# Both halves of the product of exponentials and values at the end of an attention step, behind the second pair of maxima

## The diff under test

Of the two calls of `weigh_late` in a step, the first is moved from between the first `top` and scores 2 and 3 to the end of the step. TensorE's order becomes scores 0 and 1, side jobs, first `top`, scores 2 and 3, second `top`, both halves of `weigh`. No instruction is added or taken out, and no wait is changed.

```diff
                         if g + 1 < GROUPS:
                             top(layer, g + 1, s, 0)
-                        weigh_late(layer, g, s, 0)
                         if g >= 0:
                             score(layer, g, s, 2)
                             score(layer, g, s, 3)
                         if g + 1 < GROUPS:
                             top(layer, g + 1, s, 1)
-                        weigh_late(layer, g, s, 1)
+                        for part in range(2):
+                            weigh_late(layer, g, s, part)
                         if s == 4 and g >= 1:
                             turn_context(layer, g - 1, 1)
```

## The program it belongs to

```python
h = _layernorm(x, ln1_g, ln1_b)
q = (h @ Wq).reshape(Bb, Ss, H, Dh)      # k and v alike
scores = jnp.einsum('bqhd,bkhd->bhqk', q, k) / jnp.sqrt(jnp.float32(Dh))
attn = jax.nn.softmax(scores, axis=-1)
ctx = jnp.einsum('bhqk,bkhd->bqhd', attn, v).reshape(Bb, Ss, Dd)
```

## The kernel as it stood

| what | value |
|---|---|
| time, median of 3 runs | 1914.98 us (1910.0 to 1915.4) |
| profiled execution: time, span | 1914.12 us, 1912.2 us |
| TensorE (PE) busy | 1720.7 us, 90% |
| VectorE (DVE) busy | 1501.3 us, 79% |
| ScalarE (ACT) busy | 1397.7 us, 73% |
| GpSimd (POOL) busy | 643.3 us, 34% |
| mean granted TensorE clock | 0.962 of full |

### One profiled run, no edit

The page is one execution under the profiler, slowest core; times in us unless marked ns, Lnnn a source line. Parts: engine busy times, 40 slices in busy tenths (PEclk is TensorE's granted clock), DMA queues, the critical chain, the costliest instruction groups (busy, mean ns, idle before and its releaser), DMA issues. The chain is left out here.

```text
span 1912.2 us, 41418 instructions
## 1 busy us (share of the span) xinstructions
PE 1720.7 (90%) x15628; PEld 754.9 (39%) x15628; DVE 1501.3 (79%) x2306; ACT 1397.7 (73%) x2709; POOL 643.3 (34%) x1036
## 2 busy tenths in 40 slices
PE   3879999999999998998496799999999999998994
PEld 2322223223223235898273222232223223237894
DVE  4979999999999973544555999999999999935544
ACT  4479998998898986443234589988998998894441
POOL 4700033153243332575014600141333153243663
PEclk9889999999999999999696999999999999999997
DMA  3332232210010003675203200100100110024676
GB/s 118 129 135 77 84 116 96 99 44 20 22 43 27 15 18 122 199 247 167 88 1 99 86 22 20 37 22 20 37 28 21 34 47 20 5 88 134 217 244 200
DMA packets 93204, 155.15 MB, mean 81 GB/s; under 512 B 29712, under 2 KB 56848, under 8 KB 93008
## 3 DMA queue, kind: packets, MB, share of 16 engines
q1 hardware_dynamic: 83920, 133.78, 22.1%
q0 software_dynamic: 9088, 18.76, 2.8%
HBM read 93.93 MB, written 56.44 MB: 79 GB/s over the span
## 5 line engine op out<-in xcount | busy, mean ns | idle before, releaser
L1012 DVE TENSOR_REDUCE nmax<-ps 128x2 f32<-128x1024 f32 x1024 | 1180.9, 1215 | 91.5 <-PE ps L1578 89.1
L837 ACT ACTIVATE pbuf<-ps 128x512 f32<-128x512 f32 x2048 | 1106.4, 597 | 132.9 <-PE ps L1564 111.6
L1593 PE MATMUL ps<-pbuf,vst 128*32 128x256 f32 x8192 | 655.1, 392 | 19.8 <-ACT ct L814 19.8
L1578 PE MATMUL ps<-ks,qs 48*128 48x512 bf16 x2048 | 398.6, 387 | 28.6 <-DVE nmax L1012 19.6
L1564 PE MATMUL ps<-qs,ks 51*128 51x512 bf16 x2048 | 410.1, 389 | 12.7 <-DMA qs<-nm_scratch 12.1
L1593 PEld LDWEIGHTS ps<-pbuf,vst 128*32 128x32 f32 x8192 | 163.8, 108 | 398.7 <-issue 228.2
L1564 PEld LDWEIGHTS ps<-qs,ks 51*128 51x128 bf16 x2048 | 103.9, 93 | 422.1 <-ACT pbuf L837 354.2
L544 POOL CAST nm<-negm 128x16 bf16<-128x16 f32 x64 | 13.0, 203 | 718.5 <-DVE negm L1020 718.5
L886 ACT ACTIVATE mh<-ps,wt 128x256 f32<-128x256 f32 x312 | 126.1, 470 | 144.5 <-PE ps L1702 144.5
L674 POOL DMA_INDIRECT y_scratch<-ysb,goes x156 | 151.2, 969 | 86.0 <-DVE ysb L1365 50.7
L1702 PE MATMUL ps<-mx,wt 128*128 128x256 f32 x624 | 151.8, 387 | 3.1 <-DVE mx L1347 3.1
(11 more groups left out here) (236 smaller groups left out, 1225.6 us busy)
## 6 DMA issues: line engine op xcount, KB each, us to landing
wt<-in_w SPq DMA_DIRECT2D x78, 578.0 KB, 3.9
rows_scratch<-wt SPq DMA_DIRECT2D x52, 417.5 KB, 4.4
part_scratch<-qkv SPq DMA_DIRECT2D x32, 384.0 KB, 2.6
ks<-part_scratch SPq DMA_DIRECT2D x384, 32.0 KB
qs<-part_scratch SPq DMA_DIRECT2D x384, 32.0 KB
xt<-rows_scratch SPq DMA_DIRECT2D x78, 130.0 KB
qkv<-y_scratch SPq DMA_DIRECT2D x16, 512.0 KB, 7.1
y_scratch<-ysb,goes POOLq DMA_INDIRECT x156
```

The costliest lines, as they stand in the source:

```text
L837: act.activation(pbuf[:, step % 3, u, :], ps[:, s_bank(i), :], ACT.Exp, scale=SCALE).then_inc(s_taken, 1)
L1012: dve.tensor_reduce(nmax[:, half, kh, 4 * j + 2 * u:4 * j + 2 * u + 2], ps[:, bank:bank + 2, :], AX.X, ALU.max, negate=True).then_inc(max_ ...
L1578: last = mm(ps[:, bank + hb, :], qs[G % 3][rows, pair, first:first + P], ks[G % 3][rows, pair, kh * 512:kh * 512 + 512], start=True, stop= ...
L1593: last = mm(ps[32 * u:32 * u + 32, PV_BANK, cut], vst[G % 2][:, s % 8, u, :], pbuf[:, (G * 16 + s) % 3, u, cut], start=(s % 8 == 0 and par ...
```

## Forecast, written ahead of the run

VectorE's maxima were taken to mostly set the pace. 77 us of step growth, against up to 19.8 us of copy wait, little of it on the path, gave about 1990 us; forecast 1988 us, range 1940 to 2040.

## On the chip

The kernel now needs 7.0% more time.

The changed kernel takes 2047.97 us (median of 4 runs, 2043.06 to 2051.18) against 1913.26 us for the kernel before, measured beside it (4 runs, 1910.0 to 1915.4). The ratio is 1.070, with a 95% interval of 1.067 to 1.073: slower by 134.7 us. The forecast was 1988 us, with a range of 1940 to 2040.

A forecast was written before the change was run, and what follows sets the result against it.

The forecast's parts named there:

- What bounds the kernel: Attention stages: VectorE's maxima with small extra work mostly set the pace, 2.49 us a step; TensorE has a little slack.
- The chain: Attention step: score 0, its exponential, score 3, second maxima products, both weigh halves; 2.72 us, taken as 2.6 us with overlap.
- The growth of the average step: Attention steps: calm ones of 2.3 us grow about 0.3 us, stretched ones hardly; 0.15 us on average, 77 us over 512.
- The wait for the context's copy: TensorE's wait before the first weigh half: up to 19.8 us mostly avoided by its later place, little on the path.
- The way to a faster kernel: Weigh halves together save 0.1 us or more a step, loop below VectorE's pace, copy wait gone: 1895 us; faster 0.10.
- two banks cover that: Maxima stage: VectorE gets its pairs of score blocks unevenly, but two banks were said to absorb it; no size given.

## Looking back

### Why the prediction was wrong, and what the runs showed

**Main cause.** The kernel became slower by 134.7 us (1913.26 to 2047.97 us) since the moved half of the weigh (the product of exponentials and values) no longer runs while TensorE would wait for an exponential. The scores share a ring of three PSUM banks, so score 3 of a step needs the exponential of score 0. Before the change a half of the weigh stood between them and filled that wait. Now both halves stand behind score 3, and the step is one closed chain: score 0 to score 3 1.08 us, score 3 to the weigh 0.53 us, the weigh 1.01 us, 2.62 us in all. Of 510 steps 313 last 2.59 to 2.63 us, where before 223 took 2.20 to 2.25 us. TensorE's wait of scores for exponentials went from 0.5 us to 133.3 us. The proof is a pair of runs, one execution each. With the exponential of score 0 taken over 128 of its 512 columns (the other weights left out), 0.32 us shorter, the changed kernel's calm step, one without side jobs or work on a finished context, fell by 0.32 us and its time to 1914.4 us. With the same work left out at score 3 it stayed at 2043.3 us.

**What bounds the kernel: partly right.** The prediction said that VectorE's maxima mostly set the pace, with 2.49 us a step for work and wait. In a group of 16 steps without side jobs (products of other stages that share the ring of banks) that is so on the average: it took 37.9 us before the change, and VectorE was busy for 37.7 of them, TensorE for 37.0. But the steps of such a group are not alike. Ten take 2.22 us, TensorE's own pass, and those with work on a finished context 2.71 and 2.81 us. The average of 2.49 us hides that.

**The chain: right.** The prediction followed the loop from score 0 over its exponential, score 3, the second maxima pair and both halves, added it up to 2.72 us, took off a little for halves that overlap, and said 2.6 us. Measured: 2.61 us. The two halves together hold TensorE 1.01 us where two separate ones hold it 2 x 0.57 = 1.14 us.

**The growth of the average step: wrong.** The prediction said that calm steps grow by about 0.3 us, those stretched by VectorE's extra work hardly, and took 0.15 us on average, so 77 us. Measured: the mean step went from 2.53 to 2.80 us, 0.27 us, and 510 steps together from 1288.1 to 1425.7 us, 137.6 us. Setting each step beside the same step before shows which size was off. The 283 steps that took less than 2.4 us before, more than half, grew by 0.39 us each, 111.6 us together: a calm step took 2.22 us and not 2.3 us, so it had further to grow. The other 227 grew by 26.0 us together, 0.11 us each. That they grow little was nearly right: the 48 of them that took 3.05 us or more even became shorter, by 17.3 us together. But steps in which TensorE turns a finished context grew from 2.86 to 3.19 us on average, and there the chain's growth comes on top. A cheap check was at hand in the trace of the kernel before: with every step below 2.61 us raised to 2.61 us, 340 of the 510, its sum grows by 114 us (an estimate from the starts of its scores). The average of 2.49 us cannot show this, as the short steps are averaged away in it.

**The wait for the context's copy: right in size, its effect not shown.** The prediction had up to 19.8 us of TensorE's wait vanish with little of it on the path. It vanished (0.0 us after). What that brought against the loss was not measured by itself.

**The way to a faster kernel: partly there.** The prediction's rival was that halves together save 0.1 us or more of fill and drain a step. They do save 0.13 us (1.14 to 1.01 us), and with both halves behind score 3 but apart the kernel took 2163.9 us, 116 us more than as one block. But the saving lies inside the chain and is smaller than the 0.57 us of the half that was added to it.

**VectorE's uneven pairs: "two banks cover that" is not fully shown.** In the changed kernel the pairs of maxima products start 0.85 and 1.76 us apart, where they were 1.11 us apart. With the exponential of score 0 shortened they were still 0.71 and 1.58 us apart, and the time was that of the kernel before, so uneven pairs cost nothing there that can be seen. In the order with both halves between scores 2 and 3 the median step was 2.40 us and the time 2003.8 us, and with both halves ahead of scores 2 and 3 the calm step was again 2.61 us and the time 2087.9 us, 40 us more than with both behind. The chain does not account for all of either; the rest lies in the longer steps and stays open.

**The clock and the banks.** TensorE's granted clock was 1.00 of full, the 2.4 GHz level, both before and after, from 300 to 700 us and from 1200 to 1600 us. The Trainium skill, Perfetto Trace Analysis, section Matmul Optimizations, advises that matmuls run back-to-back in batches because the engine's power follows its use. Here the larger batch had no clock to gain, and the kernel took 7% longer through a wait ahead of it. The section Optimizing Tensor Performance of the same page of the Trainium skill says that independent matmuls should rotate through different PSUM banks, so that ScalarE or VectorE empties one while the next is filled. The trace of the changed kernel agrees: score 2, whose bank was free, started 0.02 us after the exponential of score 0 began, and score 3, the fourth block for three banks, 0.63 us later.

### What to carry to other kernels

When an engine works strictly in order, as TensorE's program does here, work placed between a producer and a wait for its consumer is free up to the length of that wait. Before moving it, write down every chain through the buffers over a full turn (with a ring of n, each block to the block n places later) for the new order, and not only for the block nearest to the move. Then take the longest chain as a floor and set it against the length of each single step in the trace, not against an average: here an average of 2.49 us held 2.22 us and 3.5 us steps, and the floor of 2.61 us lifted the short ones by 0.39 us while the longest absorbed it.

### What the runs showed of the hardware that was not expected

TensorE's 16 instructions of the weigh as one block hold it 1.01 us, two blocks of 8 hold it 0.57 us each, so cutting the block in two costs 0.13 us here. With the maxima pair put between the halves, score 3 and the pair take 0.31 + 0.32 us ahead of a half, where score 3 and the pair together take 0.53 us ahead of the block, 0.10 us less. That a change from one kind of product to another costs about 0.1 us is an estimate from these two. The exponential of a 128x128 block instead of 128x512 is only 0.32 us shorter, of 0.60 us: a quarter of the columns takes about half the time.
